# Two attentions and an expert layer in one pipeline: where the small products of TensorE stand among the slots

**Trace summary.** The page is one execution under the profiler, slowest core; times in us unless marked ns, Lnnn a source line. Parts: engine busy times, 40 slices in busy tenths (PEclk is TensorE's granted clock), DMA queues, the critical chain, the costliest instruction groups (busy, mean ns, idle before and its releaser), DMA issues.

```text
span 2940.9 us, 69575 instructions
## 1 busy us (share of the span) xinstructions
PE 2663.5 (91%) x26322; PEld 1946.8 (66%) x26322; DVE 2100.0 (71%) x3794; ACT 1715.4 (58%) x3390; POOL 1145.2 (39%) x2059
## 2 busy tenths in 40 slices
PE   4788999999999999999999999999999999999875
PEld 3566666766666676666667666667666666767653
DVE  2678777777777777777777777777778777777630
ACT  1344566656666665666666566666556666655543
POOL 3114333444433344443334444333444433343323
PEclk7789999999999999999999999999999999999987
DMA  2223232332333233233323323332332333222120
GB/s 75 59 70 78 72 93 71 85 79 73 82 85 87 77 85 79 76 79 85 93 74 81 79 74 81 85 86 74 79 80 77 85 85 85 70 76 69 39 53 30
DMA packets 123450, 224.01 MB, mean 76 GB/s; under 512 B 31120, under 2 KB 51152, under 8 KB 123088
## 3 DMA queue, kind: packets, MB, share of 16 engines
q1 hardware_dynamic: 123120, 219.58, 28.6%
HBM read 49.22 MB, written 31.23 MB: 27 GB/s over the span
## 4 chain that ended last, share of the span: by engine, by line
PE 67%; DVE 15%; ACT 9%; issue 5%; POOL 2%; SPq 1%; DMA 1%; POOLq 0%; DVEq 0%; ACTq 0%
PE product L606 12%; PE ring L586 12%; PE product L610 11%; PE scores L572 6%; DVE most L803 5%; PE ring L673 5%; PE ring L677 5%; PE scores L573 4%; PE ring L648 4%; DVE stage L864 2%; DVE prob L850 2%; PE ring L656 2%; ACT gT L744 2%; ACT prob L713 2%; PE ring L663 2%
## 5 line engine op out<-in xcount | busy, mean ns | idle before, releaser
L713 ACT ACTIVATE prob<-ring 128x512 f32<-128x512 f32 (+3 forms) x1600 | 895.6, 591 | 426.0 <-PE ring L586 291.1
L800 DVE MAX8 top<-scores 128x8 f32<-128x626 f32 (+1 forms) x640 | 512.3, 806 | 365.2 <-PE scores L573 364.8
L803 DVE TENSOR_REDUCE most<-scores 128x1 f32<-128x626 f32 (+1 forms) x640 | 503.0, 797 | 239.2 <-PE scores L573 239.0
L606 PE MATMUL product<-prob,val 128*32 128x256 f32 (+1 forms) x7680 | 553.5, 361 | 0.8 <-DVE prob L850 0.5
L610 PE MATMUL product<-prob,ones 128*32 128x256 f32 (+1 forms) x7680 | 536.6, 352 | 0.0
L850 DVE SCALAR_TENSOR_TENSOR prob<-prob 128x1024 f32<-128x1024 f32 (+3 forms) x480 | 491.7, 1031 | 7.1 <-ACT prob L713 7.1
L1021 POOL TENSOR_TENSOR gz<-gz,h_old 128x640 f32<-128x640 f32 x32 | 50.3, 1572 | 913.8 <-ACT gz L747 913.8
L610 PEld LDWEIGHTS product<-prob,ones 128*32 128x32 f32 (+1 forms) x7680 | 246.4, 114 | 128.7 <-issue 28.4
L606 PEld LDWEIGHTS product<-prob,val 128*32 128x32 f32 (+1 forms) x7680 | 211.4, 113 | 180.3 <-ACT prob L713 45.5
L864 DVE RECIPROCAL stage<-stage 128x128 f32<-128x128 f32 (+1 forms) x320 | 278.6, 904 | 36.2 <-ACT stage L723 36.2
L723 ACT COPY stage<-product 128x512 f32<-128x512 f32 (+1 forms) x192 | 97.4, 508 | 291.6 <-PE product L610 291.6
(11 more groups left out here) (141 smaller groups left out, 5164.9 us busy)
## 6 DMA issues: line engine op xcount, KB each, us to landing
spill<-hx SPq DMA_DIRECT2D x32, 640.0 KB, 2.9
hxp<-spill SPq DMA_DIRECT2D x32, 640.0 KB, 3.9
stack1a<-hi SPq DMA_DIRECT2D x256, 78.2 KB, 2.1
stack1b<-hi SPq DMA_DIRECT2D x256, 78.2 KB, 2.1
stack2a<-hi SPq DMA_DIRECT2D x256, 78.2 KB, 2.1
stack2b<-hi SPq DMA_DIRECT2D x256, 78.2 KB, 2.1
expert<-experts SPq DMA_DIRECT2D x32, 514.5 KB, 3.5
h_old<-h SPq DMA_DIRECT2D x32, 320.0 KB, 2.7
```

Of the source, the lines that this page charges most:

```text
L606: pe.matmul(product[h * DK:(h + 1) * DK, 0, 0:n_c], val[a][0:m, j, h * DK:(h + 1) * DK], weights[:, h, :], start=(j == 0), stop=False)
L713: act.activation(prob[0:m, plan.place_in(phase, b, BLOCKS, RING), heads[0]:heads[-1] + 1, 0:n_c], ring[0:m, n % BANKS, 0:len(heads) * n_c] ...
L800: dve.max(top[0:m, k, :], src).then_inc(scores_free, 1)
L803: dve.tensor_reduce(most[0:m, k:k + 1], src, AX.X, ALU.max, negate=True).then_inc(scores_free, 1)
```

**Timings so far.**

| | before |
|---|---|
| median of 3 runs | 2936.85 us (2934.97 to 2945.69) |
| the profiled execution, its own time | 2943.09 us |
| its span in the trace | 2940.9 us |
| TensorE busy | 2663.5 us (91%) |
| VectorE busy | 2100.0 us (71%) |
| ScalarE busy | 1715.4 us (58%) |
| GpSimd busy | 1145.2 us (39%) |
| mean granted TensorE clock | 0.944 of full speed |
| chain of waits that ended last, by engine | TensorE 67%, VectorE 15%, ScalarE 9%, issue 5% |

**Reference program.**

```python
def _L0_attn_ref(x, ...):                       # x: (32, 626, 128), H = 4 heads of 32
    Q1, K1, V1 = heads(x, Wq1, bq1), heads(x, Wk1, bk1), heads(x, Wv1, bv1)
    local = merge(local_attn(Q1, K1, V1, 5)) @ Wo1.T + bo1     # softmax over the 5 largest scores of a row
    Q2, K2, V2 = heads(local, Wq2, bq2), heads(local, Wk2, bk2), heads(local, Wv2, bv2)
    h = x + merge(global_attn(Q2, K2, V2)) @ Wo2.T + bo2       # plain softmax
    return layernorm(h) * gamma + beta

def _L0_ffn_ref(x, ...):
    xf = x.reshape(b * s, d)
    x_attn = (layernorm(xf) * ln_g + ln_b) @ attn_w.T + attn_b + xf
    tok = x_attn.reshape(2, 8, t, d)                            # 8 experts by position
    h = gelu(einsum("meti,ehi->meth", tok, fc1_w) + fc1_b)
    y = einsum("meth,edh->metd", h, fc2_w) + fc2_b
    return gelu(y @ next_w.T + next_b)

h = mdct_frames(x)                    # 32 batches, 626 frames of 256 samples, windowed, times a 256x128 matrix
h = h + _L0_attn_ref(layernorm(h), ...)
h = h + _L0_ffn_ref(layernorm(h), ...)
```

**Patch.** Three things are changed. Many units are in other slots: with the tables T_AT and GROUP_END, blocks of products fall in slots 1, 2, 5, 7, 11, 13, 17 and 19 of X and in slots 1, 8, 13 and 16 of Y; after the change none of these slots holds a unit. Of VectorE's jobs, `limits1` of the second half moves from slot 4 to slot 1 of Y, `stats_hh` from slot 9 to 10 and `stats_h2` from slot 16 to 17. And TensorE issues the score of a slot ahead of the turned tiles of that slot, where it came behind them. No instruction is added or removed.

```diff
--- before.py
+++ after.py
@@ -75,44 +75,35 @@
     T_OFF = (-2, 0)
     T_ATTN = (1, 0)
 
+
     UNITS = {
         X: {
             3: [("rows2", -2, 1)],
-            4: [("turn_n", -3, 0)],
-            5: [("turn_n", -3, 1)],
-            6: [("mix", -3, 0)],
-            7: [("q2", -1, 0)],
-            8: [("k2", -1, 0)],
-            9: [("mix", -3, 1)],
-            10: [("up", -3, 0), ("v1", 0, 0)],
-            11: [("q2", -1, 1)],
-            12: [("k2", -1, 1)],
-            13: [("up", -3, 1), ("v1", 0, 1)],
-            14: [("up", -3, 2)],
-            15: [("up", -3, 3)],
-            16: [("up", -3, 4)],
-            17: [("up", -3, 5)],
-            18: [("rows1", 0, 0), ("up", -3, 6)],
-            19: [("up", -3, 7)],
+            4: [("turn_n", -3, 0), ("turn_n", -3, 1)],
+            6: [("mix", -3, 0), ("q2", -1, 0)],
+            8: [("mix", -3, 1), ("k2", -1, 0)],
+            9: [("up", -3, 0), ("v1", 0, 0)],
+            10: [("q2", -1, 1), ("up", -3, 1)],
+            12: [("k2", -1, 1), ("up", -3, 2)],
+            14: [("up", -3, 3), ("v1", 0, 1)],
+            15: [("up", -3, 4)],
+            16: [("up", -3, 5)],
+            18: [("rows1", 0, 0), ("up", -3, 6), ("up", -3, 7)],
         },
         Y: {
             0: [("mdct", 2, 0)],
-            1: [("mdct", 2, 1)],
-            3: [("turn", 1, 0)],
-            4: [("turn", 1, 1)],
-            5: [("q1", 1, 0)],
-            6: [("q1", 1, 1)],
-            7: [("wo2", -2, 0)],
-            8: [("wo2", -2, 1)],
-            9: [("k1", 1, 0)],
-            10: [("k1", 1, 1)],
-            11: [("rows1", 0, 1)],
-            13: [("down", -3, 0)],
-            14: [("down", -3, 1)],
-            15: [("v2", -1, 0)],
-            16: [("v2", -1, 1)],
-            17: [("next", -3, 0)],
-            18: [("next", -3, 1)],
+            2: [("mdct", 2, 1)],
+            3: [("turn", 1, 0), ("turn", 1, 1)],
+            4: [("q1", 1, 0)],
+            5: [("q1", 1, 1), ("rows1", 0, 1)],
+            6: [("wo2", -2, 0)],
+            7: [("k1", 1, 0), ("wo2", -2, 1)],
+            9: [("k1", 1, 1)],
+            10: [("down", -3, 0)],
+            12: [("down", -3, 1)],
+            14: [("v2", -1, 0)],
+            15: [("v2", -1, 1), ("next", -3, 0)],
+            17: [("next", -3, 1)],
             19: [("rows2", -1, 0)],
         },
     }
@@ -136,10 +127,10 @@
         },
         Y: {
             0: [("gelus", -3, 0)],
-            4: [("limits1", 0, 1)],
-            9: [("stats_hh", -2, 0)],
+            1: [("limits1", 0, 1)],
+            10: [("stats_hh", -2, 0)],
             15: [("limits2", -1, 0)],
-            16: [("stats_h2", -2, 0)],
+            17: [("stats_h2", -2, 0)],
         },
     }
 
@@ -685,12 +676,12 @@
             def body(it):
                 for phase in (X, Y):
                     for slot in range(TILES):
+                        if plan.s_tile(it, phase, slot):
+                            score(it, phase, slot)
                         for back, q, s in plan.t_phase(it, phase, slot):
                             for i in range(TURNED):
                                 if plan.T_AT[q][i] == s:
                                     turn(it, back, q, i)
-                        if plan.s_tile(it, phase, slot):
-                            score(it, phase, slot)
                         for u in plan.slot_units(it, phase, slot):
                             unit(it, u)
                         for back, q, s in plan.t_phase(it, phase, slot):
```

**After the run.** New time over old: 1.0235, so slower.

The kernel after takes 3008.4 us (median of 4 runs, 2997.8 to 3017.3), against 2937.6 us before: 1.0235 times the time, with a 95% interval of 1.0196 to 1.0274. It is slower by 71 us, where 42 us less had been forecast.

What follows compares the result with a forecast made beforehand. TensorE was taken to bound the steady part, though not all the time; 1.7 and 0.4 us back less 0.8 us lost, net 1.3 us in each of about 32 iterations, is 42 us: 2896 us, range 2850 to 2942 us.

Steps and rivals of the forecast that it cites:

- Less waiting for VectorE: TensorE's scores waiting for VectorE's read two slots earlier: of 2.9 us per iteration, evenly spread units give 1.7 us back.
- New waits: Later statistics jobs ahead of nrm, q2 one slot earlier and faster turnover of the ring: 0.8 us lost per iteration in all.
- nrm: Turned nrm starts 2.3 us after GpSimd finishes it; two statistics jobs feeding it run one slot, some 2 us, later.
- counter-case: Later jobs add up to 4 us, TensorE waits about 2 us for nrm each iteration, clock falls again: about 2970 us.
- the wait for attnT ahead of q2: Projection q2 starts 1.2 us after attnT is written and moves one slot up; part of the 0.8 us.
- the waits for the ring: With more units in one slot the three ring places turn over faster; part of the 0.8 us.
- The clock: Granted clock of 0.93 in the first 21 us costs about 1.5 us; fewer gaps ahead give 0.4 us back.
- Issuing the score first: Score ahead of the turned tiles hands VectorE its input before TensorE can stall on the ring; no size of its own.

Runs made afterwards that it cites:

- the kernel with narrow operations: The kernel after with GpSimd's product with gamma and last residual sum of the attention cut to one column of each tile; 2956.7 us, ratio 1.0076.

**Why the prediction was wrong.**

The forecast was 2896 us, 42 us faster than before; measured were 3008.4 us, 71 us slower. Its sum for one iteration had three terms, 1.7 and 0.4 us back and 0.8 us lost. An iteration grew by 2.4 us instead: 0.7 us of waits for VectorE, 1.0 us of other waits, and 0.7 us of TensorE's busy time.

**Less waiting for VectorE: 1.7 us back was forecast, 0.7 us was lost.** This is the step that failed. TensorE waited 2.9 us per iteration for VectorE before and 3.6 us after (72.3 and 7.6 us in 22 iterations). The reasoning was that TensorE's work spread evenly over the slots would let VectorE keep pace. But VectorE's own work is not even: at the end of phase Y it has a maximum in every slot, masks, two reciprocals of 1.75 us together and a statistics job of 1.04 us. The new table did shorten the middle of Y, by 2.6 us up to its slot 18, and TensorE then ran into VectorE in the last two slots, in two waits of 1.8 and 1.5 us. With three late units of Y put back toward these slots the kernel took 2993.9 us, 14 us less, but the two slots took 5.6 us in place of 5.8 us, so it is not that TensorE lacks work there; VectorE is late.

**Main cause.** VectorE is late at the end of Y in large part because the shift of the schedule brought a mask of VectorE behind a wide operation of GpSimd. The mask takes 1.21 us alone and took 2.20 us there, ending 1.09 us after GpSimd's operation: 1.0 us in each iteration. The new slots of the units bring this by themselves: with them alone the kernel took 3005.6 us, and its mask there 2.3 us. With GpSimd's two wide operations of the residual cut to one column, the kernel after fell from 3008.4 to 2956.7 us and the kernel before only from 2937.9 to 2924.5 us, so 38 of the 71 us went with the collision (51.7 less 13.4), and one of the two waits fell from 1.8 to 0.8 us. (The cut also ends GpSimd's chain sooner, but in the kernel after VectorE never stood idle for the sum h, so that an earlier sum could not help it.) Which engine is held depends on which starts first, and either can cost: with the three late units of Y put back, the mask came first and kept its time, GpSimd's product took 2.40 us, and VectorE stood idle 0.80 us for the sum behind it. The forecast read VectorE's busy time as a fixed amount of work and never asked what runs on GpSimd at the same moment. The Trainium skill, SBUF — State Buffer, section SBUF: two separate sides, calls the port pair that the two engines share an exclusive lock: whichever starts first holds it for the whole instruction, and a VectorE operation with two inputs in SBUF is among those that need it against a GpSimd operation that reads SBUF. The mask is one, and the trace agrees both ways: a mask that starts first holds GpSimd's sum from 1.55 to 2.11 us.

**New waits: 0.8 us was put down for all, and nrm alone took 1.2 us.** The forecast named this risk and its size of 2 us in its counter-case (2970 us), and gave it too little weight. The other parts of this term came to nothing or less: the wait for attnT ahead of q2 was 0.2 us in all, and the waits for the ring fell by 0.2 us in an iteration. The statistics of h one slot later, from slot 16 to 17, make TensorE wait 1.2 us per iteration for nrm (25.9 us in 22 iterations). With the moved jobs alone the wait was 2.8 us and the kernel took 3080.5 us. Yet it is the smaller cause here: with the jobs put back in the kernel after, the wait went and the time fell only by 18 us, to 2990.8 us, because in the whole change the same jobs make phase Y 1.1 us shorter. The forecast was right that the place of the statistics job sets this wait: with the sum h written 3.5 us earlier it stayed, since VectorE reached the job only 1.0 us earlier.

**The clock: 0.4 us back was forecast, and it fell more.** TensorE's busy time grew by 0.7 us in an iteration for the same work (14.6 us in 22 iterations). The mean granted clock of the steady part went from 0.97 to 0.94. Before, one short stretch per iteration stood at 1.2 GHz, behind a wait of 1.05 us at the end of Y. After, a longer one begins behind the wait of 1.8 us and takes in the one of 1.5 us, 6.9 us in all, and a second of 3.3 us begins as the wait for nrm ends. The argument counted the gaps, and their sum is not enough: with GpSimd's two operations cut to one column, in the kernel before and in the kernel after with its old jobs, TensorE is idle for 113 and 115 us of 2000 us, and the mean clock is 0.97 and 0.95. The second has the longer single waits, up to 1.8 us in place of 1.1 us. The Trainium skill, TensorE: Matmul & The Clock Gate, Part 1: The HAM clock gate, says that the clock follows how busy TensorE has been; the traces agree, as in both kernels the falls looked at come at the end of such waits or soon behind them. No run held the clock fixed, so the share of the falls in the 71 us is not shown.

**Issuing the score first: reckoned as a help, and it cost.** Alone it took 2989.3 us, 52 us more than before, with the waits for VectorE up from 67.0 to 87.0 us in 2000 us. Two reasons are likely, and neither was tested by itself. The turned tiles of a slot used to fill the time before the score could be issued, and now stand behind it. And a mask starts sooner after the first residual sum of GpSimd has begun, and took 1.83 us in place of 1.30 us, with a wait behind it that grew from 0.76 to 1.55 us.

**What stays open.** 18 us between the kernel after with its old jobs and the kernel before, both without the collision, were not divided between new units and new order. Two more collisions of the same kind are in the kernel after: a mask of 1.86 us beside the first residual sum, and a small operation of the moved `limits1` that took 1.55 us in place of 0.16 us beside the last sum of the feed-forward part. The first was in every kernel with the new order; the second went only together with the other moved jobs. So neither has a price of its own. Nor does the main collision have a fixed one: with the late units and both statistics jobs put back the kernel took 2972.4 us, although a mask of 2.25 us was still there.

**What to carry to other kernels.**

An engine's busy time is not its work: a VectorE operation with two inputs in SBUF that met a GpSimd operation was held here, or held it, so look at what GpSimd does in the stretch where VectorE is the late one, and compare the mean of one and the same operation in both profiles. To level one engine's work over the slots, write down the load of the other engines by slot too; the wait moves to the slot where the second engine has most. Try the parts of a schedule change one by one before adding up their costs: here they cost 68, 143 and 52 us alone and 71 us together.

**What the runs showed of the hardware.**

- A mask of 1.21 us on VectorE took 2.20 us when it started 0.44 us after a GpSimd operation of 1.55 us. Started first, it kept its 1.21 us, and GpSimd's sum took 2.11 us. The time that an operation is held counts as busy: VectorE's busy time grew by 2.9 us in an iteration with the same work.
- GpSimd's operations on 5 columns, mostly 0.20 us, took 1.0 us and more where a mask ran. In the kernel with narrow operations one of them, at 1395.28 us, took 1.33 us beside the mask of 1395.02 us.
- The granted clock fell to 0.5 though TensorE was busy for 94% of the steady part of the kernel before (1783 of 1891 us); one wait of 1.05 us stood ahead of the fall. With equal idle time in 2000 us (113 and 115 us) the mean clock was 0.97 where the longest wait for VectorE was 1.1 us, and 0.95 where it was 1.8 us.
